# A graph network of four layers on one core: operands read from PSUM, gates spread over four stages, sort compares tile by tile

## The chip, the cores and the metric

The kernel runs on one core of a Trainium2 chip. The metric is the time of one execution in microseconds of device time, the median over several runs. The engines: PE (TensorE), DVE (VectorE), ACT (ScalarE), POOL (GpSimd) and SP (SyncE, here a DMA queue); PSUM is the memory that PE writes, SBUF the other one on the chip.

## The reference

12500 nodes with 128 features, 212500 edges (src, dst) with a weight and 128 attributes. Each of four layers normalizes x, applies a graph layer and adds its result to x:

```python
# layer 0: weighted sum over edges     layer 2: gated messages
msgs = (x @ weight)[dst] * edge_weight[:, None]          # summed by src
gate = sigmoid(edge_attr @ W_gate + b_gate)
filt = edge_attr @ W_filt + b_filt
messages = gate * filt * node_hidden[dst]                # mean by src
# layer 1: three attention layers, softmax over the edges of a dst, summed by dst
# layer 3: the largest message per dst
msgs = z[dst] @ Wd + z[src] @ Ws + edge_weight[:, None] * ww + bm
agg = segment_max(msgs, dst)
```

## The kernel before

The program is a row of phases, each with its own instruction stream per engine; a barrier stands between two of them. Edges are worked in 104 groups (ROWS) of 2048 edges, 16 tiles (TPR) of 128, or in 52 chunks of two groups (attention). Two phases `sort_edges` find each edge's place in the order by src and by dst and write it there; `lay_out_segments` makes row indices, weights and segment flags from the order. Then come the stages over edges: `gather_and_sum` for layer 0 (here the first gather), `attend` three times, `gather_and_sum` for layer 2 (the later gather), and `largest_messages` (the last pass). Phases over nodes stand between them (`update_nodes`).

In every stage over edges POOL issues one indirect DMA per tile, L445 (scatter), L703, L1599 and L1910 (gathers of table rows by an index column in SBUF): 1664 per stage. A gather's rows land in two buffers per group (four per chunk in attention), and POOL waits for the engine that last reads a buffer: PE's sums `summed` in the gathers, `freed` in attention, PE's turns `turned` in the last pass. SP loads the next group's indices when the rows that used them have landed.

- **Sort** (L333 to L381, DVE): per group a cast `short` (L338) and two compares `hot` (L341) against a wide iota make all one-hots in bfloat16, the tile index innermost; then for each quad of tiles `compare` (L349, L353) and, one quad later, `read_answers` (L366), which PE feeds (count L413, read L420); `place` (L381) releases POOL.
- **Sums** (SumPass, attend): per tile DVE makes a one-hot (L627, L1694, tensor_scalar on iota), PE multiplies the rows by it (L660, L1823), DVE adds the window to `acc` (L654, L1715).
- **Gated filters** (class GatedFilters) ride in the first gather (104 units of 8 tiles, in every group) and in the first two attention stages (52 each): PE turns 4 tiles (L1368), ACT copies (L1386), PE multiplies two tiles at a time (L1378), DVE adds the biases (L1400 gate, L1402 filter), ACT takes the sigmoid (L1392) when both halves are there, DVE multiplies (`combine`, L1411), and ACT's queue stores to `gated_kept`. `step_of` and `turns` say which unit a stage does.
- **Attention** (`attend`): ACT fills `column` from the rows (L1609), PE turns it into scores (L1774), DVE and PE scan, ACT takes exp, PE turns the weights back into `ps_x`, ACT copies them beside the rows (L1621), DVE scales the rows by them in four quarters (L1684), between its adds for the previous chunk.
- **Last pass**: DVE adds edge weight times `wide` to each tile of gathered rows (L1979), PE turns them (L1931), ACT copies to `rows_t` (L1956), DVE scans for the largest (L1990), PE turns back (L1939), ACT copies and stores.

## Time and profile before

| what | value |
|---|---|
| median of 3 runs | 22164.11 us (22160.96 to 22176.02) |
| the profiled execution, its span | 22195.93 us, 22194.2 us |
| POOL busy | 14505.8 us (65%) |
| DVE busy | 11506.0 us (52%) |
| PE busy | 10818.2 us (49%), mean clock 0.756 |
| ACT busy | 2466.6 us (11%) |
| stretch of the first and second sort | 2221 and 2203 us |
| of the first gather | 2435 us |
| of the three attention stages | 2323, 2327 and 2290 us |
| of the later gather, the last pass | 2199 and 2298 us |

Rows of the trace read so: line, engine, operation, written tile <- read tiles, partitions x elements and type, count, then busy time, mean in ns, and idle time ahead of it with what ended it. "issue" is time in which the engine waited for nothing that the profile shows. A page's p_ ahead of a name stands for the phase.

### The profile page before, as it was taken

To read this page: it belongs to the slowest core of one execution; us is meant where nothing else is said; L and a number is where in the kernel's file an instruction comes from. 1 tells how busy PE (TensorE), PEld (TensorE's weight loads), DVE (VectorE), ACT (ScalarE), POOL (GpSimd) and SP (SyncE) were. 2 spreads that over 40 slices of the span, in tenths; PEclk is the share of its full clock that TensorE was granted. 3 is DMA by queue.
4 is the path that set the end of the run, shared out by engine and by line. 5 is a ranking of instruction groups with operands and counts; after the bars stand their busy time and mean duration, and the time that the engine had idled before them with its cause. 6 is when DMAs were issued, how large, how long until landed. Compare 5 with 4: busy or idle time off the path is not lost. (4 is left out here: it accounts for less than half of the span.)

```text
span 22194.2 us, 223298 instructions
## 1 busy us (share of the span) xinstructions
PE 10818.2 (49%) x46701; PEld 8249.6 (37%) x46701; DVE 11506.0 (52%) x38536; ACT 2466.6 (11%) x5484; POOL 14505.8 (65%) x14342
## 2 busy tenths in 40 slices
PE   6666676664466652554424454233333333334344
PEld 4444464443455542343313333122233333222223
DVE  5777677775454543555545555344444444434443
ACT  0000000000211111111101111000011000012221
POOL 0777717775466656777667776677754777457775
PEclk9999999999777775777757777566665666655655
DMA  1333320001233332222222222211122333333333
GB/s 41 101 103 105 101 20 4 4 4 29 80 91 90 91 91 75 70 72 72 69 63 69 72 72 69 47 42 41 41 55 90 102 101 101 105 98 96 97 97 113
DMA packets 1967397, 1600.58 MB, mean 72 GB/s; under 512 B 784983, under 2 KB 1715827, under 8 KB 1950843
## 3 DMA queue, kind: packets, MB, share of 16 engines
q0 software_dynamic: 454464, 740.12, 13.3%
q1 hardware_dynamic: 1054960, 635.67, 10.3%
q10 hardware_dynamic: 457608, 221.53, 3.5%
q14 instruction: 333, 2.73, 0.0%
q8 instruction: 32, 0.52, 0.0%
HBM read 1122.25 MB, written 486.96 MB: 73 GB/s over the span
## 5 line engine op out<-in xcount | busy, mean ns | idle before, releaser
L1599 POOL DMA_INDIRECT p_rows<-gat_table,p_meta x4992 | 5247.5, 1051 | 1665.4 <-issue 1521.2
L703 POOL DMA_INDIRECT p_rows<-table_l,p_meta x3328 | 3274.0, 984 | 1792.8 <-issue 1030.9
L1823 PE MATMUL p_ps_sum<-p_hot,p_rows 128*102 128x256 f32 (+3 forms) x9984 | 2409.2, 393 | 256.3 <-DVE p_hot L1694 255.6
L1715 DVE TENSOR_TENSOR acc<-p_ps_sum,acc 102x256 f32 (+1 forms) x2496 | 1042.8, 418 | 2846.7 <-PE p_ps_sum L1823 2719.5
L660 PE MATMUL p_ps_sum<-p_hot,p_rows 128*128 128x256 f32 (+1 forms) x6656 | 1653.4, 409 | 1615.6 <-DVE p_rows L730 1411.0
L445 POOL DMA_INDIRECT ordered_dst<-p_moved,p_place x1664 | 1655.7, 995 | 946.4 <-issue 525.7
L660 PEld LDWEIGHTS p_ps_sum<-p_hot,p_rows 128*128 128x128 f32 x6656 | 1448.8, 250 | 1877.3 <-issue 1430.4
L1823 PEld LDWEIGHTS p_ps_sum<-p_hot,p_rows 128*102 128x102 f32 (+1 forms) x9984 | 1817.4, 205 | 771.8 <-DVE acc L1715 257.2
L1910 POOL DMA_INDIRECT p_rows<-table_l,p_meta x1664 | 1738.4, 1045 | 541.7 <-issue 531.8
L445 POOL DMA_INDIRECT ordered_src<-p_moved,p_place x1664 | 1670.6, 1004 | 551.8 <-issue 511.8
L420 PE MATMUL p_ps_read<-p_table,p_low_t 128*128 128x98 f32 x6656 | 1731.2, 416 | 0.0
L1378 PE MATMUL p_ps_gate_filt<-p_w_gated,p_attr_t 128*128 128x256 f32 x3328 | 1199.7, 495 | 1083.2 <-ACT p_attr_t L1386 579.3
L420 PEld LDWEIGHTS p_ps_read<-p_table,p_low_t 128*128 128x128 f32 x6656 | 1579.1, 327 | 61.8 <-DVE p_picked L366 44.5
L1774 PE MATMUL p_ps_x<-ident,p_column 128*96 128x128 f32 (+1 forms) x156 | 63.0, 404 | 3011.8 <-ACT p_column L1609 3011.8
L654 DVE TENSOR_TENSOR acc<-p_ps_sum,acc 128x256 f32 x1664 | 699.3, 420 | 1412.1 <-PE p_ps_sum L660 1242.3
L1694 DVE TENSOR_SCALAR p_hot<-iota,p_meta 128x128 f32<-128x128 f32 (+1 forms) x4992 | 1350.3, 318 | 0.1
L1378 PEld LDWEIGHTS p_ps_gate_filt<-p_w_gated,p_attr_t 128*128 128x128 f32 x3328 | 723.9, 241 | 1296.1 <-issue 641.5
L400 PE MATMUL p_ps_low<-p_key_row,p_low 2*128 2x512 bf16 x832 | 499.9, 601 | 1416.2 <-DVE p_low_t L349 907.2
L353 DVE SCALAR_TENSOR_TENSOR p_equal<-p_ps_key,p_values,p_wide_after 128x128 bf16<-128x128 f32 (+1 forms) x3328 | 1183.1, 412 | 0.0
L1774 PEld LDWEIGHTS p_ps_x<-ident,p_column 128*96 128x96 f32 (+1 forms) x156 | 21.5, 138 | 3040.8 <-issue 3040.8
L366 DVE SCALAR_TENSOR_TENSOR p_picked<-p_ps_read,p_hot 128x98 f32<-128x98 f32 x3328 | 906.2, 323 | 284.4 <-PE p_ps_read L420 284.4
L627 DVE TENSOR_SCALAR p_hot<-iota,p_meta 128x128 f32<-128x128 f32 (+1 forms) x3328 | 1026.1, 356 | 0.1
(310 smaller groups left out, 17876.3 us busy)
## 6 DMA issues: line engine op xcount, KB each, us to landing
p_attr<-ordered_src SPq DMA_DIRECT2D x208, 512.0 KB, 4.2
gated_kept<-p_gated ACTq DMA_DIRECT2D x208, 512.0 KB, 2.8
p_factor<-gated_kept SPq DMA_DIRECT2D x104, 1024.0 KB
best_rows<-p_back ACTq DMA_DIRECT2D x104, 1024.0 KB
p_moved<-in_edge_attr SPq DMA_DIRECT2D x207, 512.0 KB, 5.1
p_rows<-table_l,p_meta POOLq DMA_INDIRECT x4992
p_rows<-gat_table,p_meta POOLq DMA_INDIRECT x4992
sums<-p_out SPq DMA_DIRECT2D x130, 256.0 KB, 2.4
```

Of the source, the lines that this page charges most:

```text
L353: last = nc.vector.scalar_tensor_tensor(equal[i][:, t % QUAD, 0:n_keys], ps_key[i][:, first:first + n_keys], values[h][:, field * TPR + t: ...
L420: last = nc.tensor.matmul(ps_read[pair % 2][:, t % 2, :], low_t[i][:, t % QUAD * P:(t % QUAD + 1) * P], table[pair % 2][:, :], start=True, ...
L445: pool.indirect_dma_start(out=ordered, out_offset=bass.IndirectOffsetOnAxis(ap=place[h][:, t:t + 1], axis=0), in_=moved[h][:, t, :], in_of ...
L627: last = self.nc.vector.tensor_scalar(self.hot[h][:, pair, j * P:P + j * WIN], self.k.iota[:, 0:P + j * P], at, w, ALU.is_equal, *(() if w ...
L660: last = self.nc.tensor.matmul(self.ps[pair % n][0:self.width, 0:P + j * P], row_of_tile(2 * pair + j), self.hot[h][:, pair, j * P:P + j * ...
L703: pool.indirect_dma_start(out=rows[h][:, t, :], out_offset=None, in_=table, in_offset=bass.IndirectOffsetOnAxis(ap=index[:, t:t + 1], axis ...
L1378: last = self.nc.tensor.matmul(self.ps_gf[:, 2 * j:2 * j + 2, :], self.attr_t[i][:, t * P:(t + 1) * P], self.w[:, :, :], start=True, stop= ...
L1599: pool.indirect_dma_start(out=rows[j][:, t, :], out_offset=None, in_=table, in_offset=bass.IndirectOffsetOnAxis(ap=of[:, a, u:u + 1], axis ...
L1694: last = nc.vector.tensor_scalar(hot[a][:, pair, q * P:P + q * WIN], k.iota[:, 0:P + q * P], index[j][:, a, 2 * TPR + t:2 * TPR + t + 1], ...
L1715: nc.vector.tensor_tensor(to, ps_sum[pair % SLOTS][0:W, :], to, ALU.add).then_inc(s["added"], 1)
L1823: last = nc.tensor.matmul(ps_sum[pair % SLOTS][0:W, 0:P + q * P], rows[j][:, a * TPR + 2 * pair + q, :], hot[a][:, pair, q * P:P + q * WIN ...
L1910: pool.indirect_dma_start(out=rows[h][:, t, :], out_offset=None, in_=table, in_offset=bass.IndirectOffsetOnAxis(ap=index[:, t:t + 1], axis ...
```

## The change

1. Sort: the wide iota and the cast go. `hot` is laid out [tile, half, 128], and each quad of tiles makes its 8 one-hots by tensor_scalar with the tile's key as scalar, inside `compare`.
2. Gated filters: the four stages (first gather, three of attention) do 52 units each; in the first gather each group does 4 tiles. The biases, split by a new phase into three bfloat16 parts that add up to the float32 value, are put into PSUM by one matmul of three rows ahead of the two products. ACT takes the sigmoid from PSUM, and `combine` multiplies the filter half in PSUM by the gate, two tiles at a time; the single PSUM tile is free after it (`made`).
3. Attention: `scale_rows` reads the weights from `ps_x`; PE's next score turn waits for the four quarters (`rows_scaled`).
4. Last pass: PE turns the raw rows; DVE's copy out of PSUM adds edge weight (a row of weights per group, loaded over all partitions) times `w_column` (one scalar per feature).

```diff
@@ sort_edges @@
-    hot = [sb(f"hot{h}", [P, P + NB, TPR], BF16) for h in range(2)]
-    short = [sb(f"short{h}", [P, 2 * TPR], BF16) for h in range(2)]
+    hot = [sb(f"hot{h}", [P, TPR, 2, P], BF16) for h in range(2)]
-    wide_iota = sb("wide_iota", [P, P, TPR], BF16)
+    iota = sb("iota16", [P, P], BF16)
...
-                    nc.vector.tensor_copy(short[h][:, :], meta[h][:, :]).then_inc(s["shortened"], 1)
-                    dve.wait_ge(s["shortened"], q + 1 + UP)
-                    for part, n_hot in ((0, P), (1, NB)):
-                        nc.vector.tensor_tensor(hot[h][:, part * P:part * P + n_hot, :], wide_iota[:, 0:n_hot, :],
-                                                over_blocks(short[h][:, part * TPR:(part + 1) * TPR], n_hot), ALU.is_equal)
...
                         dve.wait_ge(s["answered"], (q * (2 * CH) + 2 * (c - 1) if c else q * (2 * CH)) + UP)
+                        for t in range(QUAD * c, QUAD * c + QUAD):
+                            for half, n_hot in ((0, P), (1, NB)):
+                                nc.vector.tensor_scalar(hot[h][:, t, half, 0:n_hot], iota[:, 0:n_hot],
+                                                        meta[h][:, half * TPR + t:half * TPR + t + 1], None, ALU.is_equal)
...
@@ gather_and_sum @@
-                        if extra and pair in (1, 3, 4, 6):
-                            extra.multiply(pe, it, h, (pair - 1) // 3, int(pair in (3, 6)))
-                        if extra and pair == 2:
-                            extra.turn(pe, it, h, 1)
+                        if extra and pair in (1, 4):
+                            extra.multiply(pe, it, h, pair // 4)
...
+def split_biases(nc, sb, psum, sem, k, b_gate, b_filt, parts):
...
+            c.step(nc.vector.tensor_copy(rest[:, :], whole[:, :]))
+            for i in range(3):
+                c.step(nc.vector.tensor_copy(part[:, i, 0, :], rest[:, :]))
+                nc.vector.tensor_copy(back[:, :], part[:, i, 0, :])
+                c.step(nc.vector.tensor_copy(part[:, i, 1, :], part[:, i, 0, :]))
+                if i < 2:
+                    c.step(nc.vector.tensor_tensor(rest[:, :], rest[:, :], back[:, :], ALU.subtract))
...
@@ GatedFilters @@
+    def multiply(self, pe, n, i, half):
+        pe.wait_ge(self.made, n * 4 + (2 * i + half) + UP)
+        self.nc.tensor.matmul(self.ps_gf[:, :, :, :], self.ones[:, :], self.b[:, :], start=True, stop=False, skip_group_check=True)
         if half == 0:
             pe.wait_ge(self.copied, n * 2 + i + 1 + UP)
-        pe.wait_ge(self.filtered, (n * 2 + i) * 2 + half + UP)
...
+    def gates(self, act, n, i, half):
+        act.wait_ge(self.product, n * 4 + (2 * i + half + 1) + UP)
+        act.wait_ge(self.made, n * 4 + (2 * i + half - 1) + UP)
+        self.nc.scalar.activation(self.gate[half][:, :, :], self.ps_gf[:, :, 0, :], ACT.Sigmoid).then_inc(self.sigmoid, 1)
...
+        dve.wait_ge(self.sigmoid, n * 4 + (2 * i + half + 1) + UP)
+        t = 4 * i + 2 * half
+        self.nc.vector.tensor_tensor(self.out[h][:, t:t + 2, :], self.ps_gf[:, :, 1, :], self.gate[half][:, :, :],
+                                     ALU.mult).then_inc(self.made, 1)
...
@@ attend @@
-                nc.vector.tensor_tensor(by_head, by_head, rows[j][:, t, F:F + H].rearrange("p t (h o) -> p t h o", o=1)
-                                        .to_broadcast([P, QUARTER, H, F // H]), ALU.mult).then_inc(s["rows_scaled"], 1)
+                weights = ps_x[:, P:P + R].rearrange("p (h t o) -> p t h o", h=H, o=1)[:, t, :, :]
+                nc.vector.tensor_tensor(by_head, by_head, weights.to_broadcast([P, QUARTER, H, F // H]),
+                                        ALU.mult).then_inc(s["rows_scaled"], 1)
...
+                pe.wait_ge(s["rows_scaled"], it * 16 + 4 * j + UP)
                 pe.sem_inc(k.held, 1)
                 nc.tensor.transpose(ps_x[0:R, 0:P], column[:, :], k.ident[:, :]).then_inc(s["scores_turned"], 1)
...
@@ largest_messages @@
+                    sp.dma_start(factor[h][:, :], edge_row[bass.ds(it * 2 + h, 1)].to_broadcast([P, COLS])).then_inc(factor_loaded[h], 16)
...
-                    for t in range(TPR):
-                        ins = nc.vector.scalar_tensor_tensor(rows[h][:, t, :], wide[:, :], meta[h][:, TPR + t:TPR + t + 1],
-                                                             rows[h][:, t, :], ALU.mult, ALU.add)
...
+                        nc.vector.scalar_tensor_tensor(rows_t[i][:, :], factor[h][:, c * 4 * P:(c + 1) * 4 * P], w_column[:, :],
+                                                       ps_m[i][:, :], ALU.mult, ALU.add).then_inc(copied[i], 1)
```

Left out: the new order of SP's loads, `lay_out_segments` storing the weights in order (`edge_row`), and the later gather loading its factors in two halves of 8 tiles (`gated_kept` has a row per unit).

The program's order on DVE in a sort, the start of a group and its first quad. Before:

```order
L338 CAST p_short<-p_meta 128x32
L339 REGISTER_ALU
L341 TENSOR_TENSOR p_hot<-p_wide_iota,p_short 128x2048
L341 TENSOR_TENSOR p_hot<-p_wide_iota,p_short 128x1568
L348 ISA
L349 TENSOR_SCALAR p_low_t<-p_ps_low,number 128x512
L353 SCALAR_TENSOR_TENSOR p_equal,p_parts<-p_ps_key,p_values,p_wide_after 128x128
L353 SCALAR_TENSOR_TENSOR p_equal,p_parts<-p_ps_key,p_values,p_wide_after 128x256
```

Now, from the fourth tile of a quad (the pair of L344 stands four times ahead of every quad's L347):

```order
L344 TENSOR_SCALAR p_hot<-p_iota,p_meta 128x128
L344 TENSOR_SCALAR p_hot<-p_iota,p_meta 128x98
L346 ISA
L347 TENSOR_SCALAR p_low_t<-p_ps_low,number 128x512
L351 SCALAR_TENSOR_TENSOR p_equal,p_parts<-p_ps_key,p_values,p_wide_after 128x128
L351 SCALAR_TENSOR_TENSOR p_equal,p_parts<-p_ps_key,p_values,p_wide_after 128x256
```

The two wide compares at the head of the group became four trains of eight short instructions, one ahead of each quad.

PE in the first gather, from the first pair of a group on (`ps_gate_filt` is the filters' PSUM tile, `ps_sum` the sums). Before:

```order
L1378 MATMUL p18_ps_gate_filt<-p18_w_gated,p18_attr_t0 128x256 x2
L660 MATMUL p18_ps_sum1<-p18_hot0,p18_rows0 128x256
L660 MATMUL p18_ps_sum1<-p18_hot0,p18_rows0 128x128
L1368 MATMUL p18_ps_attr<-ident,p18_attr0 128x128 x4
L660 MATMUL p18_ps_sum2<-p18_hot0,p18_rows0 128x256
L660 MATMUL p18_ps_sum2<-p18_hot0,p18_rows0 128x128
L1375 REGISTER_ALU
L1378 MATMUL p18_ps_gate_filt<-p18_w_gated,p18_attr_t0 128x256 x2
```

Now:

```order
L1406 MATMUL p19_ps_gate_filt<-p19_b_gated,p19_ones_gated 128x512
L1408 REGISTER_ALU
L1411 MATMUL p19_ps_gate_filt<-p19_w_gated,p19_attr_t0 128x256 x2
L660 MATMUL p19_ps_sum1<-p19_hot0,p19_rows0 128x256
L660 MATMUL p19_ps_sum1<-p19_hot0,p19_rows0 128x128
L660 MATMUL p19_ps_sum2<-p19_hot0,p19_rows0 128x256
L660 MATMUL p19_ps_sum2<-p19_hot0,p19_rows0 128x128
L660 MATMUL p19_ps_sum3<-p19_hot0,p19_rows0 128x256
L660 MATMUL p19_ps_sum3<-p19_hot0,p19_rows0 128x128
L1405 REGISTER_ALU
L1406 MATMUL p19_ps_gate_filt<-p19_b_gated,p19_ones_gated 128x512
L1411 MATMUL p19_ps_gate_filt<-p19_w_gated,p19_attr_t0 128x256 x2
```

The second turn inside the group is gone, a bias matmul stands ahead of each product, and three pairs of sums lie between two products.

DVE at the end of an attention chunk. Before:

```order
L1684 TENSOR_TENSOR p_rows<-p_rows 128x8x96
L1712 REGISTER_ALU
L1715 ISA
L1715 TENSOR_TENSOR acc<-p_ps_sum,acc 102x256
L1694 TENSOR_SCALAR p_hot<-iota,p_meta 128x128
L1694 TENSOR_SCALAR p_hot<-iota,p_meta 128x256
L1407 ISA
L1408 ISA
L1410 REGISTER_ALU
L1411 TENSOR_TENSOR p_gated<-p_filt,p_gate 128x512
```

Now:

```order
L1698 TENSOR_TENSOR p_rows<-p_rows,p_ps_x 128x8x96
L1726 REGISTER_ALU
L1729 ISA
L1729 TENSOR_TENSOR acc<-p_ps_sum,acc 102x256
L1708 TENSOR_SCALAR p_hot<-iota,p_meta 128x128
L1708 TENSOR_SCALAR p_hot<-iota,p_meta 128x256
L1716 ISA
L1716 TENSOR_LOAD p_base
```

The scaling has a PSUM operand; the combine left the chunk's end for four places after its pairs 2, 4, 6 and 8.

## Rows read from the trace of the kernel before

**Rows 1.** POOL by stage, groups by line: busy us, mean ns | idle before, releasers
```profile
L445 POOL DMA_INDIRECT ordered_src<-p_moved,p_place x1664 | 1670.6, 1004 | 551.8 <-issue 511.8 <-DVE p_place L381 23.2 <-DMA p_moved<-in_edge_attr 16.8
...
L445 POOL DMA_INDIRECT ordered_dst<-p_moved,p_place x1664 | 1655.7, 995 | 946.4 <-issue 525.7 <-DVE p_place L381 420.7
...
L703 POOL DMA_INDIRECT p_rows<-table_l,p_meta x1664 | 1615.7, 971 | 1199.9 <-issue 512.7 <-DMA p_meta<-meta_src 387.6 <-PE p_ps_sum L660 299.6
...
L1599 POOL DMA_INDIRECT p_rows<-gat_table,p_meta x1664 | 1756.3, 1055 | 514.7 <-issue 507.1 <-DMA p_meta<-meta_dst 7.6
...
L1599 POOL DMA_INDIRECT p_rows<-gat_table,p_meta x1664 | 1730.9, 1040 | 559.7 <-issue 507.1 <-DMA p_meta<-meta_dst 52.6
...
L1910 POOL DMA_INDIRECT p_rows<-table_l,p_meta x1664 | 1738.4, 1045 | 541.7 <-issue 531.8 <-DMA p_meta<-meta_dst 9.9
```

**Rows 2.** Stages: first and later gather (columns: length, PE, PEld, DVE, ACT, POOL, PEclk, DMA share, GB/s)
```profile
5761.00:8196.00 2435.00, 1501.57 (x5755) 1222.02 (x5753) 1214.61 (x3504) 371.63 (x515) 1615.68 (x1664) 0.79 0.32 90
...
16921.00:19120.00 2199.00, 796.33 (x3300) 688.34 (x3300) 962.72 (x2697) 0.00 (x0) 1658.36 (x1664) 0.66 0.32 101
```

**Rows 3.** Timeline, last pass, one group: start us, us, engine, line [idle before]
```profile
20500.79 3.50 DVE L1979 SCALAR_TENSOR_TENSOR p_rows<-p_wide,p_meta,p_rows 128x128 f32<-128x128 f32 x13
...
20502.53 2.58 POOL L1910 DMA_INDIRECT p_rows<-table_l,p_meta  x1 [0.30 <-issue]
...
20504.20 2.69 DVE L1990 TENSOR_TENSOR_SCAN p_best<-p_ps_d,p_best,p_rows_t 128x512 f32<-128x512 f32 x2
...
20505.41 0.95 POOL L1910 DMA_INDIRECT p_rows<-table_l,p_meta  x1 [0.30 <-issue]
```

**Rows 4.** Timeline, first sort, one group on DVE and POOL beside it
```profile
1499.99 0.18 DVE L338 CAST p_short<-p_meta 128x32 bf16<-128x32 f32 x1 [5.97 <-DMA p_values<-sort_meta]
...
1519.62 0.34 DVE L338 CAST p_short<-p_meta 128x32 bf16<-128x32 f32 x1 [2.62 <-DMA p_values<-sort_meta]
...
1520.00 2.11 DVE L341 TENSOR_TENSOR p_hot<-p_wide_iota,p_short 128x2048 bf16<-128x2048 bf16 x2
...
1520.29 1.77 POOL L445 DMA_INDIRECT ordered_src<-p_moved,p_place  x1 [0.30 <-issue]
...
1522.36 0.96 POOL L445 DMA_INDIRECT ordered_src<-p_moved,p_place  x1 [0.30 <-issue]
```

**Rows 5.** Timeline, first attention stage, end of one chunk
```profile
9524.54 0.94 DVE L1684 TENSOR_TENSOR p_rows<-p_rows 128x768 f32<-128x768 f32 x1
...
9524.75 1.65 POOL L1599 DMA_INDIRECT p_rows<-gat_table,p_meta  x1 [0.30 <-issue]
...
9526.70 1.35 POOL L1599 DMA_INDIRECT p_rows<-gat_table,p_meta  x1 [0.30 <-issue]
...
9531.17 1.28 DVE L1411 TENSOR_TENSOR p_gated<-p_filt,p_gate 128x512 f32<-128x512 f32 x2
...
9531.67 1.60 POOL L1599 DMA_INDIRECT p_rows<-gat_table,p_meta  x1 [0.30 <-issue]
```

**Rows 6.** Waits of PE in the first gather: us in total, times, longest
```profile
PE p_ps_gate_filt L1378 <- ACT p_attr_t L1386: 575.4, 205, 4.2
```

**Rows 7.** Costliest groups of the page: PE turning the scores
```profile
L1774 PE MATMUL p_ps_x<-ident,p_column 128*96 128x128 f32 (+1 forms) x156 | 63.0, 404 | 3011.8 <-ACT p_column L1609 3011.8
```

**Rows 8.** Timeline: trains of 16 tensor_scalars at the start of two stages
```profile
8682.56 3.79 DVE L1694 TENSOR_SCALAR p_hot<-iota,p_meta 128x128 f32<-128x128 f32 x16
...
8684.07 1.10 POOL L1599 DMA_INDIRECT p_rows<-gat_table,p_meta  x1 [0.30 <-issue]
...
8685.47 1.31 POOL L1599 DMA_INDIRECT p_rows<-gat_table,p_meta  x1 [0.31 <-issue]
...
16934.55 3.76 DVE L627 TENSOR_SCALAR p_hot<-iota,p_meta 128x128 f32<-128x128 f32 x16
...
16936.94 1.10 POOL L703 DMA_INDIRECT p_rows<-table_l,p_meta  x1 [0.30 <-issue]
```

**Rows 9.** Timeline: DVE across the phase that joins weights
```profile
19189.80 0.06 DVE L956 MEMSET p_eps<- 128x1 f32 x1 [11.59 <-PEq L2119]
```

More of the change, by code:

```diff
@@ L733, in add_group @@
                     between(pair)
-                    if extra and pair in (1, 3, 4, 6):
-                        extra.bias(dve, it, h, (pair - 1) // 3, int(pair in (3, 6)))
-                if extra:
-                    extra.combine(dve, it, h)
+                    if extra and pair in (2, 5):
+                        extra.combine(dve, it, 0, it, h, pair // 5)
             sums.groups(dve, add_group)
@@ new lines, in combine, with store @@
+    def combine(self, dve, n, h, m, i, half):
+        if i == 0 and half == 0:
+            dve.wait_ge(self.stored[h], m * 16 + UP)
+        dve.wait_ge(self.sigmoid, n * 4 + (2 * i + half + 1) + UP)
+        t = 4 * i + 2 * half
+        self.nc.vector.tensor_tensor(self.out[h][:, t:t + 2, :], self.ps_gf[:, :, 1, :], self.gate[half][:, :, :],
+                                     ALU.mult).then_inc(self.made, 1)
+    def store(self, eng, n, h):
+        eng.wait_ge(self.made, n * 4 + 4 + UP)
+        eng.dma_start(self.kept_dram[n + self.first], self.out[h][:, :, :]).then_inc(self.stored[h], 16)
@@ L1424, in make_masks, with finish @@
+    def finish(self, eng, times):
+        for h in range(self.buffers):
+            eng.wait_ge(self.stored[h], times * 16 + UP)
 def make_masks(nc, sb, psum, sem, k, flags, masks, row_masks, lines):
@@ L1623, in turn @@
                 last.then_inc(s["columns_filled"], 1)
[L1624 to L1627 removed]
+                extra.store(act, n, j % 2)
             with act.Fori(0, CHUNKS // 4) as it:
@@ L1720, in add_chunk @@
                         p = a * PAIRS + pair
-                        if extra and nxt is not None and p in (2, 5, 6, 9):
-                            extra.bias(dve, *step_of(*nxt), int(p > 5), int(p in (5, 9)))
+                        if nxt is not None and p in (2, 4, 6, 8):
+                            extra.combine(dve, *step_of(*nxt), int(p > 4), int(p in (4, 8)))
                         if nxt is not None:
@@ L1754, in _ @@
                 scale_rows(0, 0, a)
-            if extra:
-                for i in range(2):
-                    for half in range(2):
-                        extra.bias(dve, 0, 0, i, half)
-                extra.combine(dve, 0, 0)
             with dve.Fori(0, CHUNKS // 4 - 1) as it:
```

263 lines of the change are left out of this document (124 added, 139 removed).

## The prediction, made before the changed kernel ran

> **What bounds the kernel now.** I read first what POOL does in each stage, then a few of its DMAs next to DVE, then who is waited for. Eight stages take 18 of the 22 ms; in each, POOL issues 1664 indirect DMAs, 16 per group of 2048 edges. [rows 1] has a row for six of them (the second attention stage is like the first, the later gather stands in [rows 2]): the count, POOL's mean time for one DMA, and the idle time before them. The idle time is nearly all "issue", 507 to 532 us per stage, 0.31 us per DMA. An undisturbed DMA takes 0.95 us in a gather and 0.96 in a sort [rows 3, 4], so the floor is 1664 x (0.945 + 0.305) = 2080 us for a gather and 1664 x 1.262 = 2100 for a sort. Everything above that floor is one of two things.
>
> The first is **longer DMAs**: the mean is 1.055 us in the first two attention stages, 1.040 in the third, 1.045 in the last pass (largest messages), 1.004 and 0.995 in the sorts, and only 0.971 in the first gather. The timelines show beside what. In the last pass a DMA took 2.58 us while DVE ran a train of L1979, whose two tensor inputs both lie in SBUF; the next DMA, beside the scans L1990 (one input in PSUM, one in SBUF), took 0.95 again [rows 3]. In a sort 1.77 us beside the two L341, again two SBUF inputs [rows 4]. In attention 1.65, 1.35 and 1.60 beside L1684 and L1411, of the same kind [rows 5]. So a DVE instruction with two SBUF inputs holds POOL's DMA back, and one that reads PSUM does not.
>
> The second is the **first gather**, where POOL waited 299.6 us for PE (L660) [rows 1]. PE paces that stage: it has the filters of 8 tiles in every group and waits for ACT's copies 205 times, 575.4 us in all [rows 6].
>
> **The change, part by part**, against the profiled execution (22195.93 us; the median of the runs, 22164.11, lies 31.8 lower).
>
> *First gather.* Half of its filter work goes to the third attention stage. POOL's two row buffers need PE to be done with a group about 18 us after its rows landed (16 x 1.25 = 20.0, less some 2 us of landing). Now PE's group lasts 23.4 us (2435 / 104 [rows 2]). Half of the waits for ACT goes: 2.8 us. The filters' own PE work is this stage's 1501.6 us less the 796.3 of the later gather without filters [rows 2], 6.8 us per group; half is 3.4, and two bias matmuls come back at some 0.6 each (estimate, below 1.2 together). 23.4 - 2.8 - 3.4 + 1.2 = 18.4, and the PE waits for DVE's bias adds go too, as ACT now reads PSUM itself. That is about at the limit, so I take the whole 299.6 us as gone and keep the rest for a rival. The combine (L1411) becomes a PSUM reader: of the excess (0.971 - 0.945) x 1664 = 43 us I take 35. **-335.**
>
> *Attention.* In one chunk five DMAs beside L1684 and L1411 are too long by 0.70 + 3 x 0.41 + 0.65 = 2.58 us [rows 5]; 52 chunks make 134 us of the first stage's excess of 183 (0.11 x 1664), and I count the second alike. The third stage has no combine: 1.93 x 52 = 100 of 158. All of that loses its cause: the row weights are read from PSUM, and so is the filter half of the combine. But the tensor_scalars that make the one-hots stand in between and stay; a quarter of them (8 of 32) falls there, and the remaining excess of 49 to 58 us says what they cost elsewhere, so 17 us per stage stay. 117 + 117 + 83 = **-317**. The bounds: 368 if nothing stays, 160 if half stays. The third stage takes over the filters, hidden by PE's idle time before L1774 (3011.8 us in 156 chunks, 19.3 us each [rows 7]). The same time covers the new wait, in which PE holds the next score turn, and all sums of the chunk queued behind it, until DVE has scaled the fourth quarter: DVE does that one pair of tiles before the chunk's end, so PE waits 1 or 2 us of those 19. Without the cover it were 156 x 2 = 312 us. Bias matmuls, four sigmoids in place of two, and DVE's lost bias adds lie on engines that POOL outlasts: nothing.
>
> *Last pass.* L1979 goes and its work is done on turned rows, one input in SBUF, one in PSUM. The excess (1.045 - 0.945) x 1664 = 166 goes, **-164**. DVE has 4 such instructions and 4 scans a group, under 10 of 20 us. New is a 1 MB load a group on SP's queue; the later gather loads as much per group (its factors), and there POOL's 1658 us and 1664 x 0.305 of issue fill all but some 30 of the 2199 [rows 2]: hidden. If it came late, POOL has a group's time of slack.
>
> *Sorts.* The two L341 per group go with their excess: (1.004 - 0.957 + 0.995 - 0.957) x 1664 = 141 us. In their place DVE gets 32 short tensor_scalars per group, in four trains of eight. What one takes is not in the trace; the nearest is the train of 16 [rows 8], 0.237 us each with a mean of 192 elements. With 113 elements it is between 0.14 (by elements) and 0.237 (all fixed); I take the middle, 0.19, 6.0 us a group. How far they hold POOL: in that train two DMAs took 0.16 + 0.36 us too long, 0.14 us per us of train; in the other train one took 0.16 too long in 3.76 us, 0.04 [rows 8]. Between them, 0.09: 0.09 x 6.0 x 104 = 56 us per sort, 112 for both (50 to 175). **-29.** DVE's group now lasts 17.0 us (1499.99 to 1517.00, as 2.62 of idle time stand ahead of 1519.62 [rows 4]). It loses 2.4 (cast and L341), gains 6.0, and the trains cover part of its waits for PE: at most 20.6 against POOL's 16 x 1.262 + 0.5 = 20.7. So POOL stays the bound, barely.
>
> The Trainium skill (VectorE: DVE Perf Modes, the perf-mode tier table) gives tensor_scalar on bfloat16 in SBUF four elements a cycle; by that, an estimate: 0.237 us less 96 cycles of its 0.96 GHz, plus 28, is 0.166 us, 5.3 us a group, and the sorts would keep 0.7 us more of room.
>
> *Small things.* A phase for the bias parts: across the one-load phase before the "norm" update DVE was idle 11.59 us [rows 9]; I take 12, with 3 for the added store. **+15.**
>
> Sum: -335 - 317 - 164 - 29 + 15 = -830, so 21366 for the profiled execution and, 31.8 lower, **21334** for the median.
>
> **Rivals.**
> 1. *The first gather stays PE-bound.* 18.4 us was worked out against 18; at 20 us and 2 of landing the group lasts 22 and the stage 2290, some 150 above what I forecast: 21484. For: PE's other waits stay. Against: the copies' wait was ACT standing behind DVE's bias adds, and these are gone.
> 2. *The sorts become DVE-bound.* At 0.237 us each the trains take 7.6 us, the group 17.0 - 2.4 + 7.6 = 22.2 with no wait covered, 1.5 more than POOL's: 208 x 1.5 = 312, so 21646. It decides above 0.19.
> 3. *The trains hold POOL as L1979 did (slower than before).* If POOL cannot step in between back-to-back tensor_scalars, each group loses the 6.0 us of its trains: 208 x 6.0 = 1248 less the 112 counted, 22470. It decides from 4.5 us lost per group. For: the 2.58 us DMA, which waited for the rest of a train [rows 3]. Against: while 16 tensor_scalars ran for 3.79 us, DMAs went through and lost 0.52 [rows 8].
> 4. *It doesn't do what it says: the operand's place doesn't matter.* The new PSUM readers hold POOL as long as the old ones; only the first gather gains: 22164 - 300 - 29 + 15 = 21850. Against: the 0.95 us beside L1990. The Trainium skill (SBUF — State Buffer, Who interferes with whom) speaks against the change here: it lets two SBUF inputs hold back only a GpSimd instruction that reads SBUF, and infers that tensor_tensor leaves descriptor generation alone, while the two-port modes of copy and tensor_scalar stall it. By that rule the gains in attention and the last pass fall away and the sorts get worse. The 1.77 beside L341 and 1.65 beside L1684, both tensor_tensor, disagree with it; that one SBUF input leaves POOL alone, as the same section says, agrees with the 0.95 beside L1990.
>
> **How the numbers follow.** Forecast 0.70, rival 1 0.11, rival 2 0.11, rival 3 0.04, rival 4 0.04. A measurement of this kernel tells 0.2% (44 us) from no change. Forecast and rivals 1, 2 and 4 are faster by more than that: 0.96; slower is rival 3 alone, 0.03 of its 0.04, as at a somewhat lower loss it would come out level: 0.01. The forecast's own bounds: attention 51 more gain or 157 less, sorts 62 either way, 8 us more in the first gather; not all at once, so about 21230 to 21500. Up to 21620 it takes in rival 1 and the milder half of rival 2, with some 0.82 inside; from 21200 on the low side.
>
> **What would show it.** POOL's mean per DMA: 0.95 to 0.955 in the first gather and the last pass, 0.98 to 0.99 in attention, some 0.99 in the sorts, unchanged 0.997 in the later gather (1658 / 1664). POOL's wait for PE in the first gather gone. In the sorts POOL still without waits for DVE's places after the first; if those appear, rival 2 holds. DMAs of 2 us beside trains in the sorts would be rival 3; DMAs of 1.35 us beside the scaling of rows, rival 4. A time above 21620 or below 21200 makes the sum wrong.

## The result and the profile after

The changed kernel takes **21382.71 us** (median of 4 runs, 21367.93 to 21438.26) against 22162.53 us before (4 runs beside it): a ratio of 0.9652, 95% interval 0.9634 to 0.9669. The profiled execution took 21438.26 us, its span is 21436.5. The forecast was 21334 for the median, 49 us too low and inside its range. Its sum, however, stood between the two profiled executions, and there it said -830 where -758 was measured: the profiled execution after is the slowest of its four. And two of its terms missed by 146 and by 99 us, in opposite directions.

The first view is the table of windows of the changed kernel, one row for each of the eight stages over edges (start and end, length, then busy us and instructions of PE, PEld, DVE, ACT, POOL, PE's clock, DMA share, GB/s).

```profile
586.00:2715.00 2129.00, 1449.69 (x5766) 934.67 (x5766) 1725.92 (x10506) 199.44 (x824) 1599.71 (x1664) 1.00 0.36 106
3135.00:5260.00 2125.00, 1447.80 (x5766) 934.11 (x5766) 1724.10 (x10506) 199.44 (x824) 1598.59 (x1664) 1.00 0.04 4
5640.00:7755.00 2115.00, 1165.08 (x4742) 911.74 (x4742) 875.29 (x2696) 273.55 (x414) 1582.41 (x1664) 0.75 0.28 79
8223.00:10435.00 2212.00, 1177.73 (x5699) 883.33 (x5699) 1141.77 (x3703) 347.30 (x676) 1704.34 (x1664) 0.75 0.29 73
10937.00:13134.00 2197.00, 1174.14 (x5699) 876.12 (x5699) 1143.26 (x3703) 330.64 (x663) 1689.02 (x1664) 0.76 0.29 73
13609.00:15800.00 2191.00, 1154.87 (x5291) 850.25 (x5291) 1116.64 (x3697) 320.62 (x663) 1682.96 (x1664) 0.76 0.28 67
16302.00:18499.00 2197.00, 793.26 (x3296) 684.75 (x3296) 959.99 (x2695) 0.00 (x0) 1664.31 (x1664) 0.66 0.32 101
18986.00:21114.00 2128.00, 1024.59 (x3709) 697.56 (x3709) 809.65 (x825) 272.25 (x515) 1574.29 (x1664) 0.50 0.50 153
```

POOL's busy time divided by 1664 answers to the means of [rows 1]. In the table below a stage lasts from its first DMA's start to its last one's end, and **excess** is POOL's busy time beyond 1664 times the lower quartile of its DMAs (0.942 to 0.947 us in a gather, 0.957 or 0.958 in a sort), so the time for which DMAs were held.

| stage | POOL's mean before, after | excess before, after | length before, after | forecast, measured |
|---|---|---|---|---|
| first sort | 1.004, 0.961 | 76, 6 | 2199.1, 2128.1 | both sorts -29, -128 |
| second sort | 0.995, 0.961 | 62, 6 | 2181.4, 2124.4 | |
| first gather | 0.971, 0.951 | 45, 12 | 2434.2, 2114.3 | -335, -320 |
| attention 1 | 1.055, 1.024 | 180, 128 | 2263.4, 2211.3 | all three -317, -171 |
| attention 2 | 1.058, 1.015 | 184, 113 | 2267.3, 2196.1 | |
| attention 3 | 1.040, 1.011 | 155, 107 | 2238.0, 2190.0 | |
| later gather | 0.997, 1.000 | 88, 94 | 2190.6, 2196.2 | 0, +6 |
| last pass | 1.045, 0.946 | 167, 5 | 2270.2, 2127.4 | -164, -143 |

The stages give -756 of the -758 us between the two spans. The rest of the program comes out level, though the first stage starts 8.1 us later (the phase that splits the biases).

PE's long wait in the first gather is gone. These are rows of its table of waits (who, for what: us in all, times, longest), which answer to [rows 6]:

```profile
PE p_ps_sum L660 <- DMA p_rows<-table_l,p_meta: 822.3, 103, 10.2
...
PE p_ps_gate_filt L1406 <- DVE p_gated L1430: 109.7, 103, 1.4
...
POOL p_rows L705 <- PE p_ps_sum L660: 3.0, 10, 0.3
```

PE now waits 8.0 us per group for the rows, and POOL waits 3.0 us in all for PE, where it waited 299.6. Before, three more waits stood beside that of [rows 6]; the two for DVE are gone as well:

```profile
PE p_ps_gate_filt L1378 <- DVE p_filt L1402: 154.9, 181, 1.4
PE p_ps_sum L660 <- DVE p_hot L627: 103.7, 68, 2.0
PE p_ps_sum L660 <- DMA p_rows<-table_l,p_meta: 99.3, 35, 21.3
```

In attention DMAs are still held, but beside another instruction. The timeline at the end of a chunk, answering to [rows 5]:

```profile
9057.23 0.54 DVE L1708 TENSOR_SCALAR p_hot<-iota,p_meta 128x128 f32<-128x128 f32 x2
9057.24 1.35 POOL L1615 DMA_INDIRECT p_rows<-gat_table,p_meta  x1 [0.30 <-issue]
9057.69 0.95 DVE L1698 TENSOR_TENSOR p_rows<-p_rows,p_ps_x 128x768 f32<-128x768 f32 x1
9058.55 0.42 DVE L1729 TENSOR_TENSOR acc<-p_ps_sum,acc 102x256 f32 x1
9058.89 0.54 DVE L1708 TENSOR_SCALAR p_hot<-iota,p_meta 128x128 f32<-128x128 f32 x2
9058.89 1.35 POOL L1615 DMA_INDIRECT p_rows<-gat_table,p_meta  x1 [0.30 <-issue]
```

The DMA starts with the pair of one-hots and lasts until 0.82 us after their end. Undisturbed it lasts 0.94 to 0.95; the difference, 0.12 us after a DMA's start, is taken here for the moment from which DVE can hold it up, and it is called due then. The scaling L1698, now reading PSUM, isn't what it waits for. Over the first stage, taking for each DMA the first DVE instruction still running when it is due (it "meets" that one), 363 DMAs met a one-hot and lost 100 of the 128 us; 53 met a scaling and lost 0.5.

In the sorts, DMAs keep their length beside the trains of eight (answering to [rows 4]):

```profile
1498.99 1.37 DVE L344 TENSOR_SCALAR p_hot<-p_iota,p_meta 128x128 bf16<-128x128 bf16 x8
1499.00 0.96 POOL L443 DMA_INDIRECT ordered_src<-p_moved,p_place  x1 [0.30 <-issue]
...
1500.26 0.75 DVE L347 TENSOR_SCALAR p_low_t<-p_ps_low,number 128x512 f32<-128x512 f32 x1
1500.27 0.96 POOL L443 DMA_INDIRECT ordered_src<-p_moved,p_place  x1 [0.31 <-issue]
```

Eight take 1.27 us to the next instruction, 0.159 each. By the Trainium skill (VectorE: DVE Perf Modes, the perf-mode tier table) the estimate was 0.166, closer than the 0.19 that the sum used.

### The profile page after: what moved, and what is told of

Its sections match the earlier page's. It is cut to its first block and busy times, and to the rows that moved or that the text cites. A ratio compares the mean times of both kernels' runs of the same rounds, so it can differ in the third digit from the quotient of the medians.

```text
span 21436.5 us, 229250 instructions
## 1 busy us (share of the span) xinstructions
PE 11063.6 (52%) x47533; PEld 8090.5 (38%) x47533; DVE 11206.1 (52%) x42088; ACT 2431.6 (11%) x5587; POOL 14013.3 (65%) x14342
## 5 line engine op out<-in xcount | busy, mean ns | idle before, releaser
L1615 POOL DMA_INDIRECT p_rows<-gat_table,p_meta x4992 | 5076.3, 1017 | 1664.7 <-issue 1521.1
L705 POOL DMA_INDIRECT p_rows<-table_l,p_meta x3328 | 3246.8, 976 | 1505.5 <-issue 1044.3
L660 PE MATMUL p_ps_sum<-p_hot,p_rows 128*128 128x256 f32 (+1 forms) x6656 | 1556.5, 400 | 2252.5 <-DVE p_rows L732 1419.4
L660 PEld LDWEIGHTS p_ps_sum<-p_hot,p_rows 128*128 128x128 f32 x6656 | 1359.0, 243 | 2481.8 <-issue 2296.3
L443 POOL DMA_INDIRECT ordered_dst<-p_moved,p_place x1664 | 1598.7, 961 | 946.6 <-issue 524.5
L418 PE MATMUL p_ps_read<-p_table,p_low_t 128*128 128x98 f32 x6656 | 1885.3, 444 | 434.0 <-DVE p_picked L364 434.0
L443 POOL DMA_INDIRECT ordered_src<-p_moved,p_place x1664 | 1599.7, 961 | 552.5 <-issue 512.5
L1920 POOL DMA_INDIRECT p_rows<-table_l,p_meta x1664 | 1574.3, 946 | 562.7 <-issue 540.6
L344 DVE TENSOR_SCALAR p_hot<-p_iota,p_meta 128x128 bf16<-128x128 bf16 (+1 forms) x6656 | 1185.5, 275 | 234.6 <-DMA p_values<-sort_meta 197.2
L1411 PE MATMUL p_ps_gate_filt<-p_w_gated,p_attr_t 128*128 128x256 f32 x3328 | 1068.5, 449 | 0.8 <-ACT p_attr_t L1418 0.7
L1989 DVE SCALAR_TENSOR_TENSOR p_rows_t<-p_factor,p_w_column,p_ps_m 128x512 f32<-128x512 f32 x416 | 310.9, 747 | 1316.5 <-PE p_ps_m L1942 1316.5
```

The costliest lines, as they stand in the source:

```text
L344: nc.vector.tensor_scalar(hot[h][:, t, half, 0:n_hot], iota[:, 0:n_hot], meta[h][:, half * TPR + t:half * TPR + t + 1], None, ALU.is_equal)
L418: last = nc.tensor.matmul(ps_read[pair % 2][:, t % 2, :], low_t[i][:, t % QUAD * P:(t % QUAD + 1) * P], table[pair % 2][:, :], start=True, ...
L443: pool.indirect_dma_start(out=ordered, out_offset=bass.IndirectOffsetOnAxis(ap=place[h][:, t:t + 1], axis=0), in_=moved[h][:, t, :], in_of ...
L660: last = self.nc.tensor.matmul(self.ps[pair % n][0:self.width, 0:P + j * P], row_of_tile(2 * pair + j), self.hot[h][:, pair, j * P:P + j * ...
L705: pool.indirect_dma_start(out=rows[h][:, t, :], out_offset=None, in_=table, in_offset=bass.IndirectOffsetOnAxis(ap=index[:, t:t + 1], axis ...
L1411: last = self.nc.tensor.matmul(self.ps_gf[:, j, :, :], self.attr_t[i][:, t * P:(t + 1) * P], self.w[:, :, :], start=False, stop=True, skip ...
```

## The experiments

Each kernel is the changed one with one edit, or that of an earlier experiment with one more. Attention stages of the same code differed by up to 24 us between executions (2211.3 and 2187.4 for the first), the later gather by up to 47 (2203.1, 2156.4), so smaller differences there aren't read.

**1. One-hots taken out from among the scalings (hots_moved).**

```diff
-                            make_hots(*nxt, 0, pair)
+                            for made in {0: (0, 1), 1: (2, 3), 2: (4, 5), 7: (6, 7)}.get(pair, ()):
+                                make_hots(*nxt, 0, made)
```

> The changed kernel with the one-hots that stood among the four scalings of rows (attention) made ahead of them and after them; same instructions. In the changed kernel the DMAs beside the scalings are 53, 46 and 34 us too long per attention stage, of 128, 113 and 107 in all. Theory (cadence): DVE repeats add, two one-hots, scaling every 1.655 us, a DMA held by the one-hots lasts 1.35 us and with 0.30 of issue comes back every 1.655 us, so each next DMA meets the one-hots again. Without one-hots there the excess beside the scalings goes to under 10 us a stage, and the three stages together get 60 to 130 us shorter. Rival (it is the amount of one-hot work that counts, wherever it stands): the stages stay within 25 us in all. Rival (the scalings themselves hold POOL): the excess beside them stays at 30 to 50 us a stage.

Measured: ratio 0.9677 (0.9661 to 0.9693). The excess of the DMAs that overlap a scaling fell from 53, 46 and 34 us to 17, 26 and 26, not to under 10, and the stages took 2206.2, 2213.0 and 2204.9, 27 us more in all, no more than executions of the same code differ. The theory of the cadence falls: the whole excess is 129, 135 and 127 us, and it moved to the places where the one-hots now stand. The amount of one-hot work counts. That the scalings don't hold POOL shows in the DMAs that met one: some 200 per stage, which lost 0.4, 4 and 3 us.

**2. The one-hots' numbers in PSUM (hots_psum).**

```diff
-    SLOTS = 4
+    SLOTS = 2
...
+    ps_iota = psum("ps_iota", [P, 2 * P], F32)
...
-                    last = nc.vector.tensor_scalar(hot[a][:, pair, q * P:P + q * WIN], k.iota[:, 0:P + q * P],
+                    last = nc.vector.tensor_scalar(hot[a][:, pair, q * P:P + q * WIN], ps_iota[:, 0:P + q * P],
...
+            nc.vector.tensor_copy(ps_iota[:, :], k.iota[:, 0:2 * P])
```

> The changed kernel with the numbers that attention's one-hots are compared with lying in PSUM, and two PSUM tiles for the sums in place of four, to make room. Theory (the one-hots, whose one tensor input and output lie in SBUF, are what still holds POOL in attention): the excess of POOL's DMAs falls from 128, 113 and 107 us to under 30 in each stage, the three stages get 230 to 320 us shorter, the kernel comes to some 21100. Rival (adds and scalings hold POOL too, as they write SBUF): 60 us or more stay in each stage. Rival (the slower read of PSUM, or two PSUM tiles in place of four, makes DVE or PE late): POOL waits for freed rows, and the stages get longer.

Measured: 21112.96 us, ratio 0.9509 (0.9494 to 0.9525). The windows of the three attention stages:

```profile
8220.00:10306.00 2086.00, 1205.95 (x5699) 872.62 (x5699) 1285.77 (x3704) 347.19 (x676) 1577.60 (x1664) 0.77 0.30 77
10810.00:12895.00 2085.00, 1192.67 (x5699) 859.98 (x5699) 1285.17 (x3704) 330.52 (x663) 1576.51 (x1664) 0.78 0.30 77
13375.00:15460.00 2085.00, 1190.83 (x5291) 847.07 (x5291) 1264.25 (x3698) 320.51 (x663) 1576.70 (x1664) 0.77 0.28 70
```

DVE is busy 144 us longer per stage (1285.77 against 1141.77 in the first), and the stages are 345 us shorter in all: the excess is 8, 7 and 8 us. The theory holds, with somewhat more than the 230 to 320 us expected.

**3. and 4. The scaling from SBUF again, with the one-hots from SBUF (scale_sbuf) and from PSUM (scale_sbuf_clean).**

```diff
-                weights = ps_x[:, P:P + R].rearrange("p (h t o) -> p t h o", h=H, o=1)[:, t, :, :]
+                weights = rows[j][:, t, F:F + H].rearrange("p t (h o) -> p t h o", o=1)
```

> The changed kernel with the rows in attention scaled by the copies of the weights in SBUF again. Theory (the hold passes from one instruction to the next: with a scaling from SBUF a DMA waits for the scaling, with one from PSUM often for the one-hots ahead of the next): the excess beside the scalings returns to some 95 to 105 us per stage, the attention stages get longer by 50, 50 and 64 us, 164 in all. Rival (the prediction's own sum, 1.93 us per chunk): 100 us per stage, 300 in all. Rival (the operand's place doesn't matter here and the gain came from the filters): within 30 us in all.

> The kernel of hots_psum (attention's excess 8 us per stage) with the rows scaled by the copies of the weights in SBUF: the scaling's own price, with no one-hots from SBUF beside it. Theory (each DMA that comes due during a scaling waits for its end): four scalings of 0.95 us in 5.9 us, three or four DMAs per chunk at 0.3 to 0.5 us, 52 chunks: 50 to 100 us per stage. Rival (with the one-hots in PSUM the scaling alone, like the long instructions of the last pass, meets few DMAs): under 20 us per stage.

Measured: with the one-hots from SBUF the excess beside the scalings returned to 97, 98 and 90 us, as expected, but the stages got only 23, 33 and 36 us longer (ratio 0.9697, 0.968 to 0.9713), 92 in all: none of the three sums. With the one-hots from PSUM the same edit cost 109, 123 and 100 us (ratio 0.966, 0.9642 to 0.9677), the upper end of the theory's 50 to 100 or more. A timeline of that kernel:

```profile
9047.03 0.95 DVE L1699 TENSOR_TENSOR p_rows<-p_rows 128x768 f32<-128x768 f32 x1
9047.26 1.54 POOL L1616 DMA_INDIRECT p_rows<-gat_table,p_meta  x1 [0.30 <-issue]
...
9048.23 0.73 DVE L1709 TENSOR_SCALAR p_hot<-p_ps_iota,p_meta 128x128 f32<-128x128 f32 x2
9048.88 0.95 DVE L1699 TENSOR_TENSOR p_rows<-p_rows 128x768 f32<-128x768 f32 x1
9049.11 1.54 POOL L1616 DMA_INDIRECT p_rows<-gat_table,p_meta  x1 [0.30 <-issue]
```

The DMA of 9047.26 is due at 9047.38, waits for the scaling's end at 9047.98, and lasts the usual 0.82 us beyond it. The four kernels make a square, excess per attention stage:

| | one-hots from SBUF | one-hots from PSUM |
|---|---|---|
| scaling from SBUF | 152, 147, 143 | 116, 129, 106 |
| scaling from PSUM | 128, 113, 107 (the change) | 8, 7, 8 |

Either of the two costs about 109 us per stage alone, and both together 139 above the last cell. That is why taking one away brought so little: with the scaling from SBUF beside them, 161 DMAs of the first stage met a one-hot and lost 37 us, where 363 had lost 100. (The right column also has two PSUM tiles for the sums in place of four; POOL waited for neither DVE nor PE there.)

**5. All of the first gather's filters by the new path (first_gather_full).** Each group does 8 tiles, with products ahead of pairs 1, 3, 5 and 7, as in attention; some units are then done twice.

```diff
-                    if extra and pair in (2, 5):
-                        extra.combine(dve, it, 0, it, h, pair // 5)
+                    if extra and pair in (2, 4, 6, 7):
+                        extra.combine(dve, it * 2 + h, h, it, int(pair > 4), int(pair in (4, 7)))
...
-                        if extra and pair in (1, 4):
-                            extra.multiply(pe, it, h, pair // 4)
+                        if extra and pair in (1, 3, 5, 7):
+                            extra.multiply(pe, it * 2 + h, int(pair > 3), int(pair in (3, 7)))
+                        if extra and pair == 3:
+                            extra.turn(pe, it * 2 + h, h, it, 1)
```

> The changed kernel with the first gather doing the filters of 8 tiles in every group again, as before, but by the new path (bias put in by PE, sigmoid and product from PSUM); the attention stages do their 52 units as in the changed kernel, so some units are done twice. In the changed kernel PE waits 8.0 us per group for rows (822 us in 103 groups), so it needs 12.3 of the 20.3 us. Theory (the new path alone would have freed PE): four more tiles cost PE 3.5 to 5 us per group, POOL's wait for PE stays under 20 us and the stage within 30 us of the changed kernel's 2114. Rival (the spreading is what did it): PE's group comes to 18 us or more again, POOL waits 100 to 300 us for PE and the stage takes 2220 to 2430.

Measured: ratio 0.9763 (0.9746 to 0.9779); the first gather took 2393.6 us. Its waits:

```profile
PE p_ps_gate_filt L1409 <- DVE p_gated L1433: 538.6, 308, 2.1
...
POOL p_rows L705 <- PE p_ps_sum L660: 221.7, 53, 7.2
```

The rival holds: PE stood 538.6 us in front of its single PSUM tile, waiting for the combine, and POOL for PE. The new path alone would not have freed PE with the products in these places; others weren't tried.

**6. The sorts' numbers in float32 (sort_f32_iota).**

```diff
-                                nc.vector.tensor_scalar(hot[h][:, t, half, 0:n_hot], iota[:, 0:n_hot],
+                                nc.vector.tensor_scalar(hot[h][:, t, half, 0:n_hot], k.iota[:, 0:n_hot],
```

> The changed kernel with the numbers that the sorts' tensor_scalars read in float32 in place of bfloat16 (the output stays bfloat16). In the changed kernel the trains hold POOL for nothing: mean 0.961 us against 0.957, 6 us of excess per sort, where the prediction had 56. Theory (bfloat16 is what makes these trains free; the same kind of instruction in float32 is what holds POOL in attention): mean 0.975 to 1.00, 30 to 70 us more per sort. Rival (a scatter in the sorts isn't held by an instruction with one tensor input, or the short instruction leaves room between): mean stays under 0.965 and each sort within 8 us. If the instruction is slower, a group of DVE may pass POOL's 20.3 us; then POOL waits for places.

Measured: ratio 0.9668 (0.964 to 0.9696); the sorts took 2138.5 and 2136.6 us, 10 and 12 more, with 15 and 16 us of excess for 6 and 6. Type counts for something, but the theory's 30 to 70 falls; the rival's limit of 8 is passed too.

**7. and 8. Trains of 24 added tensor_scalars in the gathers (trains_a, trains_b).** Their numbers lie in SBUF as bfloat16 or float32, or in PSUM, or there are two operations.

```diff
+                for i in range(TRAIN):
+                    nc.vector.tensor_scalar(scratch[:, i, :], numbers[:, :], k.number[:, :], *second)
```

> The changed kernel with 24 added tensor_scalars at the end of each group of the two gathers, whose results nobody reads: in the first gather bfloat16 in and out, in the later gather float32 in and out, both from SBUF. Excess now: 12 us in the first gather, 93 in the later. Theory (float32 from SBUF holds POOL, bfloat16 doesn't): first gather within 8 us of 2114, later gather 50 to 150 us longer than 2196 (24 x 0.2 x 104 = 500 us of train, at 0.1 to 0.3 us lost per us). Rival (a train holds POOL whatever its type): both get longer alike. Rival (float32 too leaves POOL alone and in attention something else held it): both unchanged.

> The changed kernel with the same 24 added tensor_scalars, in the first gather float32 with the numbers in PSUM, in the later gather float32 from SBUF with two operations (compare, then multiply by a second scalar), as the first gather's own one-hots have. Theory (one input in PSUM leaves POOL alone): first gather within 8 us of 2114. For the two operations: the first gather's own one-hots cost it 8 us; if the second operation is why, the later gather stays within 15 us of 2196; if it is only that few of them met a DMA, it gets longer as with one operation.

Measured: ratios 0.9666 and 0.9665. First gather 2114.8 us with bfloat16, 2112.1 with PSUM; later gather 2176.4 and 2182.9. The DMAs that met a train lost 3 us in all (bfloat16, 314 met), 12 (float32, 367), 18 (two operations, 480) and 0.2 (PSUM, 502). PSUM is free, as expected. Float32 from SBUF holds POOL, but here by 0.03 us per DMA met. That is far from the 50 to 150 us of the theory and from the 0.22 to 0.28 us per DMA of attention's one-hots. With the second operation it is 0.04, so that isn't what makes one-hots cheap.

**9. The same train in attention (trains_attention),** with the one-hots from PSUM.

```diff
+                for i in range(24):
+                    nc.vector.tensor_scalar(scratch[:, i, :], k.iota[:, 0:P], k.number[:, :], None, ALU.is_equal)
```

> The kernel of hots_psum with 24 added float32 tensor_scalars from SBUF, results unread, after every 16 tiles in attention; the same train cost the later gather 12 us of excess where it stood alone, 0.03 us per DMA met. Theory (it is attention's DMA that is held more easily, by whatever float32 instruction): 0.15 us or more per DMA met, 50 to 120 us per stage. Rival (it is the pair of one-hots between an add and other work, not the DMA): the train costs 5 to 25 us per stage as in the gather.

Measured: ratio 0.9574 (0.9556 to 0.9591); excess 26, 10 and 102 us. In the third stage 23 DMAs took 4.3 to 5.6 us each, in the first 4 took over 5, in the second none. One of them:

```profile
13649.16 4.77 DVE L1749 TENSOR_SCALAR p_scratch<-iota,number 128x128 f32<-128x128 f32 x24
13649.50 5.13 POOL L1617 DMA_INDIRECT p_rows<-gat_table,p_meta  x1 [0.30 <-issue]
13654.93 0.95 POOL L1617 DMA_INDIRECT p_rows<-gat_table,p_meta  x1 [0.30 <-issue]
```

The train ends at 13653.93, the DMA 0.70 later: POOL was kept out for the rest of the train. So a DMA that meets back-to-back float32 instructions either slips in after the running one or waits for the last; both happen with the same code, and what decides is open. Over the 8, 7 and 8 us of experiment 2 that is the rival's 5 to 25 in the first stage, hardly anything in the second, and the theory's 50 to 120 in the third.

**10. and 11. The last pass's instruction with both tensors in SBUF (mix_sbuf), and cut in four (mix_sbuf_short).**

```diff
+                            nc.scalar.copy(plain[i][:, :], ps_m[i][:, :]).then_inc(moved[i], 1)
...
-                                                       ps_m[i][:, :], ALU.mult, ALU.add).then_inc(copied[i], 1)
+                                                       plain[i][:, :], ALU.mult, ALU.add).then_inc(copied[i], 1)
```

> The changed kernel with the last pass's turned rows copied to SBUF by ACT ahead of DVE's addition of the edge weights, so that this one instruction has two tensor inputs in SBUF; nothing else. Theory (the operand's place is what freed POOL in the last pass): 4 such instructions a group, some 0.6 us each, 2.4 us x 104 = 250 us of them; in the kernel before 4.3 us of L1979 per group cost 164 us, so 80 to 160 us come back, POOL's mean goes from 0.946 to 1.00 or more. Rival (the gain came from having 4 long instructions in place of 16 short ones, not from PSUM): mean stays at 0.946 to 0.955.

> The kernel of mix_sbuf (turned rows copied to SBUF, excess 9 us in the last pass) with each of the four additions of edge weights per group cut in four, 16 of 128 elements in four trains, some 4.4 us per group like L1979 in the kernel before. Theory (back-to-back short instructions with two SBUF inputs hold POOL to the train's end, and long ones that stand alone seldom meet a DMA): excess 30 to 120 us. Rival (after the copy the instructions stand where they meet no DMA, whatever their length): under 20 us; then what L1979 cost came from standing in one train at the group's start.

Measured: ratios 0.966 (0.9632 to 0.9688) and 0.9687 (0.9669 to 0.9705). Last pass 2132.3 us with 9 us of excess, and 2189.1 with 20. The theory falls in the first, and mostly in the second (30 to 120 us of excess expected; the stage is 62 us longer than in the change, but POOL's pauses of over 1 us grew by 65, from 50 to 116, so this isn't longer DMAs). A timeline of the first:

```profile
20008.53 0.94 POOL L1921 DMA_INDIRECT p_rows<-table_l,p_meta  x1 [0.30 <-issue]
20008.92 0.75 DVE L1996 SCALAR_TENSOR_TENSOR p_rows_t<-p_factor,p_w_column,p_plain 128x512 f32<-128x512 f32 x1 [5.14 <-ACT p_plain L1968]
...
20009.78 0.95 POOL L1921 DMA_INDIRECT p_rows<-table_l,p_meta  x1 [0.30 <-issue]
20010.11 0.75 DVE L1996 SCALAR_TENSOR_TENSOR p_rows_t<-p_factor,p_w_column,p_plain 128x512 f32<-128x512 f32 x1 [0.44 <-ACT p_plain L1968]
```

Each instruction begins after the DMA beside it was due and ends before the next one is. Of 416 only 16 began 0.25 to 0.55 us ahead of a DMA's start, and those cost it 0.08 to 0.35 us: it ended 0.82 us after the instruction. In the changed kernel 260 DMAs met L1989, which reads PSUM, and lost 0.002 each. So the place counts for each meeting, but here there are few.

**12. Both remaining holders taken away (both_psum):** experiment 2, and in the later gather ACT copies the factors into PSUM.

```diff
+                            last = nc.scalar.copy(ps_factor[b][:, :, :], factor[h][:, 4 * b:4 * b + 4, :])
...
-                        nc.vector.tensor_tensor(part, part, factor[h][:, a:a + TPR // 2, :], ALU.mult).then_inc(multiplied[h], 1)
+                        last = nc.vector.tensor_tensor(part, part, ps_factor[b][:, :, :], ALU.mult)
```

> The kernel of hots_psum, and in the later gather ACT (idle there) copies the kept factors into four free PSUM tiles, so that the multiplication of the rows has one tensor input in SBUF and one in PSUM. Same arithmetic. Theory (a tensor_tensor with two SBUF inputs holds a DMA until it ends, one with PSUM doesn't): the excess beside the multiplication, 52 to 82 us in the runs so far, falls under 5, the later gather comes to 2105 to 2120 us, the kernel to 21000 to 21070, 40 to 90 less than 21113 (against the kernel before 0.946 to 0.949). Rival (the place doesn't matter for a long instruction, as the last pass's copied rows suggest): the later gather stays at 2160 to 2200, the kernel at 21113.

Measured: **20992.68 us** (20987.31 to 20994.02), ratio 0.9478 (0.9465 to 0.949) to the kernel before, which ran at 22152.17 beside it. The later gather took 2110.8 us, its excess is 8. A row of its timeline, with a DMA beside it, and then the same place in the changed kernel:

```profile
17000.13 2.48 DVE L748 TENSOR_TENSOR p_rows<-p_rows,p_ps_factor 128x512 f32<-128x512 f32 x4 [9.48 <-DMA p_rows<-table_l,p_meta]
...
17001.29 0.94 POOL L707 DMA_INDIRECT p_rows<-table_l,p_meta  x1 [0.30 <-issue]
```

```profile
17019.47 2.36 DVE L732 TENSOR_TENSOR p_rows<-p_rows,p_factor 128x1024 f32<-128x1024 f32 x2 [10.24 <-DMA p_rows<-table_l,p_meta]
...
17020.69 1.97 POOL L705 DMA_INDIRECT p_rows<-table_l,p_meta  x1 [0.30 <-issue]
```

The operation, the amount and the place in the group are the same; the factor's memory differs, and each instruction takes half the elements. 187 DMAs met L748 and lost nothing, 180 met L732 and lost 82 us. That half the length alone would do it is unlikely: in experiment 10 the 16 DMAs that started soon after an instruction of 128x512 from SBUF waited for its end. This kernel is faster than the one before and than the change.

## Why the prediction was right in sum and wrong in two terms

- **What bounds the kernel** (POOL's DMAs, their floor, and DVE instructions from SBUF that hold them): right. With the holders gone (experiment 12), the eight stages take 2078 to 2125 us, where the floors, 2080 and 2100, put them but for POOL's pauses (last section).
- **First gather, -335:** measured -320, and the whole wait went. The working was too dear: PE's group was to take 18.4 us, near its limit of 18, and takes 2114.3 / 104 - 8.0 = 12.3. PE's work fell by 3.2 us a group (1501.57 to 1165.08), near the forecast's 2.2. But the waits for ACT went whole, 5.5 us a group, where half was counted; those for DVE, 2.5, went with no number in the sum; 1.0 of the 23.4 had been waiting for rows; and 1.1 for the combine came. Rival 1 fell, with more room than its 0.11 supposed. (Its price has a slip: 2290 is 190 us above the 2100 forecast for the stage, not 150.) Experiment 5 shows that the new path without the spreading was not enough, with the products in its places.
- **Attention, -317:** measured -171, near the lower bound of 160. The failed step is the price of the one-hots. The forecast let 66, 66 and 75 us of excess stay (17 where the scalings stand, 49 to 58 elsewhere); 128, 113 and 107 stayed. It took each long DMA's excess for the price of the instruction beside it. The scaling's own price was about right (100 a stage forecast, 100 to 123 in experiment 4), but the one-hots have the same price, hidden as long as the scaling was there too (the square above). The forecast even had the right sentence, that they "stand in between and stay", and priced them at what they cost while hidden. The Trainium skill (SBUF — State Buffer, Who interferes with whom) says that a tensor_scalar in a two-port mode can hold POOL. Experiment 2 agrees (109 us a stage); the bfloat16 train of experiment 7, 0.01 us per DMA met, hardly does. This half of the section should have been weighed against the sum. Its other half, the inference that tensor_tensor leaves descriptor generation alone, does not carry over to experiments 4 and 12. But these DMAs take their indices from a column in SBUF, and the same section of the Trainium skill lets two SBUF inputs contend with a GpSimd instruction that reads SBUF. So rival 4 was too quick in concluding from it that the gains fall away; no run separates the two readings.
- **Last pass, -164:** the excess fell by 162, but the stage by 143. POOL's 14 pauses in this stage grew from 29.0 to 50.3 us, which is about the difference; the new 1 MB load, called hidden, was added there, but that it is the cause is not shown (last section). The reason given for the gain isn't borne out whole: with the operand in SBUF the instruction would have cost some 4 to 6 us, not 164 (experiment 10). What had cost 164 was L1979's train of 16 [rows 3]: 293 DMAs met it and lost that much. Four instructions of a longer kind, apart, cost little from either memory.
- **Sorts, -29:** measured -128. The term for the trains, 112, is 12 at most. It was drawn from float32 trains [rows 8]; the sort's whole excess is 6 us with bfloat16 and 15 or 16 with float32 (experiment 6). DVE kept ahead of POOL: rival 2 fell, at 0.159 us each.
- **Small things, +15:** -2, with 8 us for the new phase.
- **Rival 3** did not come in the sorts, but the mechanism exists: experiment 9's DMAs of 5 us are it, in float32.
- **Rival 4** fell: 2 x 2 in experiments 2 to 4, and experiment 12.

The two misses, +146 and -99, cancel most of the way; with the smaller ones the sum is 72 us off between the profiled executions, and 49 for the median. That it came out so near is partly luck.

## What to carry to other kernels

Two holds on one resource need not add up: here 109 and 109 us alone, 139 together, as a DMA that one of them delays may then miss the other. So price each holder with the others gone, and take away both or expect little. Reading one operand from PSUM freed POOL each time it was tried (scalings, one-hots, factors), even where DVE became 144 us busier per stage. A fit of the sum is no proof of its terms: read each stage apart.

## What the hardware did that was not expected

- The hold is mutual. In the sorts 448 tensor_scalars of the trains last 0.40 to 0.50 us in place of 0.25, each to 0.01 us before the end of the DMA beside it, while POOL's DMA keeps its 0.96. The Trainium skill (SBUF — State Buffer, Who interferes with whom) says that, between a DVE instruction in a two-port mode and GpSimd, whoever issues first blocks the other; the trace agrees (0.48, the median, for 0.25).
- One-hots of the same shape and type cost 0.22 to 0.28 us per DMA met in attention and 0.02 to 0.04 in the gathers. Experiment 9 shows that it isn't the stage alone, as its three stages differ; what decides whether a DMA slips in is open.
- POOL pauses at every 112th DMA, for 1.7 to 1.9 us in the sorts and 2.0 to 2.3 in the gathers and in the last pass before; in attention there are no such pauses. In the last pass of the changed kernel they take 2.2 to 5.1 us, where the DMA share is 0.50 (153 GB/s) against 0.34 (96 GB/s) before. The busier transfers alone aren't the reason: in experiment 11, with a share of 0.49 (148 GB/s), all 14 take 2.17 us, beside 68 pauses of 1.1 to 1.4 us at the start of other groups. The cause stays open.
